# A two-layer graph network: ScalarE fetches 14 edge tiles row by row from its own DMA queue

## What was changed

The code that fetches tiles by rows is made into a class `ByRow`, with `rows0` and `rows1` to issue, and is used twice for each layer: for SP with the same tiles and steps as before (ten and seven), and for ACT with seven more tiles in each layer. In layer 0 ACT's tile is the seventh of octets 22, 35, ... 100; its 128 rows are issued in the 26 half octets of octets 8 to 20 (then 21 to 33, and so on), five or so ahead of each half's wait for gathers. In layer 1 it is the fourth tile of groups 30, 56, ... 186, issued over 26 groups, five or so behind each relu. POOL leaves these 14 tiles out. ACT's buffers are the two halves of `hotT[:, 2]` and of `w1a` that were free. The row numbers of a tile are now read behind the wait for those of the tile before, and one semaphore counts them.

```diff
+        class ByRow:
+
+            def __init__(self, name, tiles, rows_of, numbers, ahead=None):
+                self.tiles, self.rows_of, self.numbers = tiles, rows_of, numbers
+                self.sem = ahead.sem if ahead else [sem(f"s_rows_{name}_{q}") for q in range(2)]
+                self.known = ahead.known if ahead else sem(f"s_numbers_{name}")
...
+                self.at = {step: (j, a, b) for j, (_, shares_) in enumerate(tiles) for step, a, b in shares_}
...
+        def spread(tile, first, steps):
+            return tile, [(first + i, P * i // steps, P * (i + 1) // steps) for i in range(steps)]
+
+        TAIL0, TAIL1 = ((NTILE - 1, [(o, 0, E - (NTILE - 1) * P)]) for o in (97, 202))
+        rows_sp0 = ByRow("sp", [spread((18 + 10 * j) * TO + TO - 1, 6 + 10 * j, 10) for j in range(9)] + [TAIL0],
...
+        rows_act0 = ByRow("act", [spread((22 + 13 * j) * TO + TO - 2, 14 + 26 * j, 26) for j in range(7)],
+                          lambda j: hotT[:, 2, (2 + j % 2) * D:(3 + j % 2) * D], hotT[0:1, 1, P:3 * P].bitcast(I32))
+        rows_act1 = ByRow("act", [spread((30 + 26 * j) * GT + GT - 1, 2 + 26 * j, 26) for j in range(7)],
+                          lambda j: w1a[:, 2 + j % 2, :], w1b[0:1, 2:4, :].rearrange("p a d -> p (a d)").bitcast(I32), rows_act0)
+        alone0, alone1 = ({k: (rows, j) for rows in who for j, (k, _) in enumerate(rows.tiles)}
+                          for who in ((rows_sp0, rows_act0), (rows_sp1, rows_act1)))
...
+        def row_values(eng, rows, j, r, top):
+            a, b = j % 2 * P + r, j % 2 * P + min(r + BATCH, rows.size(j))
             _, v = nc.values_load_multi_w_load_instructions(
-                numbers[0:1, a:b], engines=[eng.engine], min_val=0, max_val=top,
+                rows.numbers[0:1, a:b], engines=[eng.engine], min_val=0, max_val=top,
...
+        def rows0(eng, rows, step):
+            j, a, b = rows.at.get(step, (0, 0, 0))
+            if a == 0 and b:
+                eng.wait_ge(rows.known, 16 * (rows.loads + j + 1))
+                row_numbers(eng, rows, j + 1, src)
+                if j >= 2:
+                    eng.wait_ge(s["dv0"], 2 * (rows.tiles[j - 2][0] // TO) + 2)
+            for r in range(a, b):
+                if r % BATCH == 0:
+                    rows.held[:] = row_values(eng, rows, j, r, N - 1)
+                eng.dma_start(rows.rows_of(j)[r:r + 1, :], h0_tab[bass.ds(rows.held[r % BATCH], 1), :]).then_inc(rows.sem[j % 2], 16)
...
                 for h in range(2):
+                    rows0(eng, rows_act0, 2 * (o - WEIGHED0) + h)
                     eng.wait_ge(s_g0[o % R0][h], gathered0(o, h))
...
+            row_numbers(eng, rows_act0, 0, src)
             table_root(0)
...
             for o in range(-WEIGHED0, STEPS0):
+                if o == EARLY:
+                    eng.wait_ge(s["tab"], 32 * len(T_PIECES))
...
-                if o in issue0:
-                    rows_by_number(*issue0[o])
+                rows0(eng, rows_sp0, o)
...
+            eng.wait_ge(s["c_q"], NPAIR)
+            eng.wait_ge(s["row_st"], 16)
+            eng.wait_ge(s["st_p"], PQ_STORED)
+            row_numbers(eng, rows_act1, 0, row_tab)
             for g in range(-1, STEPS1):
                 if g + 1 < NGRP:
                     relu(g + 1)
+                rows1(eng, rows_act1, g)
```

More of the change, by code:

```diff
@@ L209, in gnn_program @@
         BATCH = 32
[L210 to L228, removed]
+        class ByRow:
[3 more added lines that the diff above has]
+                self.known = ahead.known if ahead else sem(f"s_numbers_{name}")
+                self.sent = [ahead.here(len(ahead.tiles) - 2 + (q + len(ahead.tiles)) % 2) if ahead else 0 for q in range(2)]
+                self.loads = len(ahead.tiles) if ahead else 0
+                self.held = []
+                self.at = {step: (j, a, b) for j, (_, shares_) in enumerate(tiles) for step, a, b in shares_}
+            def size(self, j):
+                return self.tiles[j][1][-1][2]
+            def here(self, j):
+                return self.sent[j % 2] + 16 * sum(self.size(i) for i in range(j % 2, j + 1, 2))
@@ new lines, in spread @@
+        def spread(tile, first, steps):
+            return tile, [(first + i, P * i // steps, P * (i + 1) // steps) for i in range(steps)]
+        TAIL0, TAIL1 = ((NTILE - 1, [(o, 0, E - (NTILE - 1) * P)]) for o in (97, 202))
+        rows_sp0 = ByRow("sp", [spread((18 + 10 * j) * TO + TO - 1, 6 + 10 * j, 10) for j in range(9)] + [TAIL0],
+                         lambda j: hotT[:, 2, j % 2 * D:(j % 2 + 1) * D], hotT[0:1, 0, P:3 * P].bitcast(I32))
+        rows_sp1 = ByRow("sp", [spread((36 + 32 * j) * GT + GT - 1, 2 + 32 * j, 32) for j in range(6)] + [TAIL1],
+                         lambda j: w1a[:, j % 2, :], w1b[0:1, 0:2, :].rearrange("p a d -> p (a d)").bitcast(I32), rows_sp0)
@@ L230, in gathered0 @@
+        assert NTILE == NT - 1 and NTILE % GT == 3 and len({k // GT for k in alone1}) == len(alone1) == 14 and len(alone0) == 17
         def gathered0(o, h):
@@ L276, in gnn_program @@
             "step scan flagsum oct rows_out masks prep baseout basein "
-            "rel_go pstep floats rel_in keys_in key16_in key_st row_no row_st preT preC wrap x_again "
+            "rel_go floats rel_in keys_in key16_in key_st row_no row_st preT preC wrap x_again "
             "stats0 sqrt0 norm0_a norm0_d norm0_p zeroed xs_pad tab tab_t tab_c tab_m tab_e "
@@ L298, in gnn_program @@
         s_xl = [sem(f"s_xrows{q}") for q in range(2)]
[L299 to L302, removed]
         s_k = [sem(f"s_keys{q}") for q in range(2)]
@@ L405, in sp_row_numbers, with row_numbers, rows1 @@
             eng.dma_start(row_tab.rearrange("(p e) -> p e", p=PB), typ_i.rearrange("p g e -> p (g e)")).then_inc(s["row_st"], 16)
-        def row_values(eng, numbers, a, b, top):
+        def row_numbers(eng, rows, j, table):
+            if j < len(rows.tiles):
+                k, n = rows.tiles[j][0], rows.size(j)
+                eng.dma_start(rows.numbers[:, j % 2 * P:j % 2 * P + n], table[k * P:k * P + n].rearrange("(a e) -> a e", a=1)
+                              ).then_inc(rows.known, 16)
+        def row_values(eng, rows, j, r, top):
+            a, b = j % 2 * P + r, j % 2 * P + min(r + BATCH, rows.size(j))
             _, v = nc.values_load_multi_w_load_instructions(
-                numbers[0:1, a:b], engines=[eng.engine], min_val=0, max_val=top,
+                rows.numbers[0:1, a:b], engines=[eng.engine], min_val=0, max_val=top,
                 skip_runtime_bounds_check_because="they are row numbers of the graph's edges, as the gathers read them")
             return v
+        def rows0(eng, rows, step):
[9 more added lines that the diff above has]
+                eng.dma_start(rows.rows_of(j)[r:r + 1, :], h0_tab[bass.ds(rows.held[r % BATCH], 1), :]).then_inc(rows.sem[j % 2], 16)
+        def rows1(eng, rows, step):
+            j, a, b = rows.at.get(step, (0, 0, 0))
+            if a == 0 and b:
+                eng.wait_ge(rows.known, 16 * (rows.loads + j + 1))
+                row_numbers(eng, rows, j + 1, row_tab)
+                if j >= 2:
+                    eng.wait_ge(s["sum1"], rows.tiles[j - 2][0] // GT + 1)
+            for r in range(a, b):
+                if r % BATCH == 0:
+                    rows.held[:] = row_values(eng, rows, j, r, N * T - 1)
+                eng.dma_start(rows.rows_of(j)[r:r + 1, :], p_rows[bass.ds(rows.held[r % BATCH], 1), :]).then_inc(rows.sem[j % 2], 16)
         def sp_x(eng):
@@ L1454, in weigh @@
                         if k in alone0:
-                            j = alone0[k]
-                            eng.wait_ge(s_a0[j % 2], rows_alone(ALONE0, j))
-                            row = row_alone0(j)
+                            rows, j = alone0[k]
+                            eng.wait_ge(rows.sem[j % 2], rows.here(j))
+                            row = rows.rows_of(j)
                         ins = eng.activation(G0[:, t, 0:D], row, ACT.Copy, scale=w_t[:, o * TO + t:o * TO + t + 1])
@@ L1629, in q_rows_out @@
                 eng.dma_start(c_rows[:, 2 * p:2 * p + 2, :], cntb[0:T, :, :]).then_inc(s["st_c"], 16)
[L1631 to L1650, removed]
+            row_numbers(eng, rows_sp0, 0, src)
             eng.wait_ge(s["tab"], 32 * len(T_PIECES))
@@ L1710, in finished @@
                 eng.dma_start(out[c * CW:(c + 1) * CW, :], o_st[0:CW, :]).then_inc(s["upd_st"], 16)
[L1712 to L1729, removed]
             eng.wait_ge(s["row_st"], 16)
-            numbers(0)
+            row_numbers(eng, rows_sp1, 0, row_tab)
             for g in range(-2, STEPS1):
@@ L1742, in f1_sp @@
                     finished(c)
-                if g in issue1:
-                    rows_by_number(*issue1[g])
+                rows1(eng, rows_sp1, g)
             eng.wait_ge(s["upd_st"], 16 * NCH + 16)
@@ L1771, in total @@
                 if n < GT:
-                    j = alone1[g * GT + n]
```

(5 more changed lines are left out.)

## What the kernel has to compute

```python
h = relu(layernorm(x))
x = x + segment_sum((h @ W0.T + b0)[src] * edge_weight[:, None], dst)       # layer 0
h = relu(layernorm(x))
m = relu(concat(h[src], h[dst]) @ W1[type] + b1[type]) @ W2[type] + b2[type]  # layer 1
agg = segment_sum(m, dst)
x = x + gru_cell(agg, h)                # W_ih, W_hh, b_ih, b_hh
```

## Where the time went without the edit

| | us |
|---|---|
| median of 3 runs (lowest to highest) | 2122.07 (2119.05 to 2122.08) |
| the profiled execution, its own time | 2122.12 |
| its span, first to last instruction | 2120.3 |
| POOL busy | 1565.8 (74%) |
| PE busy | 1265.0 (60%) |
| DVE busy | 900.6 (42%) |
| ACT busy | 571.0 (27%) |

### One profiled run, no edit

The page is one execution under the profiler, slowest core; times in us unless marked ns, Lnnn a source line. Parts: engine busy times, 40 slices in busy tenths (PEclk is TensorE's granted clock), DMA queues, the critical chain, the costliest instruction groups (busy, mean ns, idle before and its releaser), DMA issues.

```text
span 2120.3 us, 29576 instructions
## 1 busy us (share of the span) xinstructions
PE 1265.0 (60%) x6646; PEld 1082.7 (51%) x6646; DVE 900.6 (42%) x2542; ACT 571.0 (27%) x1502; POOL 1565.8 (74%) x1658
## 2 busy tenths in 40 slices
PE   2445445445445445445556777776677667677776
PEld 2433333334334334334345676666666666666665
DVE  7633232332332333233234555555555455555454
ACT  4633333333333333333231111111111111111111
POOL 6777777777777777777567777777777777777774
PEclk7566667666666666666668877888988887888887
DMA  8323323333333333323244444444444444444442
GB/s 190 95 81 89 90 78 93 87 80 90 87 81 90 89 80 91 88 80 94 67 132 110 109 109 115 116 109 111 118 110 114 115 110 116 114 111 114 114 114 61
DMA packets 179672, 214.40 MB, mean 101 GB/s; under 512 B 55311, under 2 KB 125585, under 8 KB 178992
## 3 DMA queue, kind: packets, MB, share of 16 engines
q0 software_dynamic: 52640, 107.91, 21.0%
q1 hardware_dynamic: 125608, 103.77, 16.9%
q10 hardware_dynamic: 1244, 0.79, 0.2%
HBM read 176.31 MB, written 35.99 MB: 100 GB/s over the span
## 4 chain that ended last, share of the span: by engine, by line
POOL 73%; issue 24%; PE 1%; DMA 1%; DVE 1%; ACT 0%; POOLq 0%; SPq 0%; DVEq 0%; ACTq 0%
POOL accs L1297 36%; POOL G L1673 15%; POOL edge L1673 15%; POOL g_more L1673 7%; DMA accs<-in_edge_weight_dram 0%; PE bank L1580 0%; DMA accs<-h_tab,src_t 0%; PE bank L1543 0%; PE bank L1883 0%; DMA p_tab<-hot 0%; DMA edge<-p_tab,src_t 0%; ACT accs L1458 0%; PE bank L1896 0%; PE bank L1906 0%; PE bank L1907 0%
## 5 line engine op out<-in xcount | busy, mean ns | idle before, releaser
L1297 POOL DMA_INDIRECT accs<-h_tab,src_t x765 | 722.2, 944 | 233.2 <-issue 232.6
L1872 PE MATMUL bank<-qwin,hotT 128*128 128x128 f32 x1662 | 300.1, 336 | 307.7 <-DVE hotT L1760 296.9
L1543 PE MATMUL bank<-accs 128*125 128x133 f32 x1662 | 329.3, 369 | 220.8 <-ACT accs L1458 172.5
L1543 PEld LDWEIGHTS bank<-accs 128*125 128x125 f32 x1662 | 308.5, 272 | 263.4 <-issue 127.8
L1872 PEld LDWEIGHTS bank<-qwin,hotT 128*128 128x128 f32 x1662 | 255.3, 235 | 343.0 <-DVE hotT L1760 329.5
L1673 POOL DMA_INDIRECT G<-p_tab,src_t x334 | 316.1, 946 | 122.2 <-issue 101.5
L1673 POOL DMA_INDIRECT edge<-p_tab,src_t x331 | 313.8, 948 | 100.9 <-issue 100.6
L1458 ACT ACTIVATE accs<-accs,edge 128x128 f32<-128x128 f32 x765 | 244.4, 391 | 478.9 <-DMA accs<-h_tab,src_t 478.8
L1830 ACT ACTIVATE rows<-rows 128x512 f32<-128x512 f32 x208 | 130.9, 630 | 654.5 <-DVE rows L1770 637.1
L1883 PE MATMUL bank<-hot,rows 128*128 128x128 f32 x1662 | 284.8, 329 | 1.9 <-ACT rows L1830 1.1
L1883 PEld LDWEIGHTS bank<-hot,rows 128*128 128x128 f32 x1662 | 269.2, 246 | 2.3 <-ACT rows L1830 2.3
(11 more groups left out here) (178 smaller groups left out, 1322.1 us busy)
## 6 DMA issues: line engine op xcount, KB each, us to landing
qwin<-q_tab SPq DMA_DIRECT2D x416, 64.0 KB
hotT<-h_tab SPq DMA_DIRECT2D x1162, 0.5 KB
nodew<-key_tab SPq DMA_DIRECT2D x52, 256.0 KB
nodehot<-key_tab SPq DMA_DIRECT2D x52, 256.0 KB
w1a<-p_tab SPq DMA_DIRECT2D x778, 0.5 KB
accs<-h_tab,src_t POOLq DMA_INDIRECT x765, 2.5
p_tab<-st SPq DMA_DIRECT2D x25, 224.0 KB
p_tab<-hot SPq DMA_DIRECT2D x25, 224.0 KB
```

Of the source, the lines that this page charges most:

```text
L1297: eng.indirect_dma_start(slot0(o % R0)[:, t, 0:D], None, x if o < EARLY else h0_tab, bass.IndirectOffsetOnAxis(src_t[:, k:k + 1], 0)).then ...
L1543: ins = eng.matmul(pb[SUM_BANK[o % 4]][0:CW, 0:FW], ones_of(o % HR)[:, t, :], slot0(o % R0)[:, t, :], start=t == 0, stop=t == last)
L1872: ins = eng.matmul(pb[2 + g % 2][:, t * D:(t + 1) * D], hotT[:, g % HT, t * P:(t + 1) * P], qwin[:, g % NG, t // PR, :], start=True, stop= ...
```

## A guess before measuring

POOL's own time per gather was taken to bound the kernel, 97% of the span: 2122.1 - 8.7 (layer 0) - 8.8 (layer 1) + 0 for ACT and other edits = 2104.6 us; stated range 2100 to 2115.

## Timing with the edit

Faster: a run takes 0.83% less time than it did.

The changed kernel takes 2103.64 us (median of 4 runs, 2101.27 to 2105.3), the kernel before 2121.83 beside it; the ratio is 0.9917, 95% interval 0.9902 to 0.9932, that is 17.6 us less (14.4 to 20.8; 18.2 by the two medians). The forecast was 2104.6.

What follows compares the result with a forecast made beforehand.

Steps and rivals of the forecast that it cites:

- POOL's own time sets the pace: Both layers: POOL's busy and issue time is 97% of the span; seven gathers fewer per layer save 8.7 and 8.8 us.
- A fetch on ACT costs what it costs on SP: ACT's issuing: 0.405 us a row and 2.12 us a register load, together 4.64 us an octet in layer 0.
- The dearer bound from the prologue's DMAs: Upper bound on ACT's row price from its seven prologue DMAs: 0.66 us at their mean, 0.80 at the dearest.
- The wait for gathers covers it: ACT waits 5.02 us an octet in layer 0, against 4.64 of fetching; 3.08 a relu in layer 1, against 2.32.
- The overlap: ACT in layer 0: issuing may run beside weighing, hiding up to 2.56 us an octet; none of it counted.
- The ring takes the first 41 us: Layer 0: POOL first stops when ACT is about 41 us late, 0.45 us an octet over 91 octets.
- Rival 1: ACT becomes the bound of layer 0, from 0.49 us a row with no overlap: 2266 us, or 2149; 10 in 100.
- Rival 2: Nothing gained: shared DMA engines make each gather 11 ns dearer, eating the 17.5 us: 2122 us; 8 in 100.
- Other edits at 0: SP's later row-number reads, added waits in both layers and DVE's extra instruction in layer 1: 0 us in sum.

Runs made afterwards that it cites:

- run without overlap: Changed kernel plus a wait in layer 0, so ACT's weighing so far finishes before each half octet's fetches: 2101.73 us, ratio 0.9914 to the kernel before.
- every 7th octet: Changed kernel with thirteen layer 0 tiles for ACT in place of seven, one in each 7th octet: 2234.32 us, ratio 1.0513 to the kernel before.
- every 8th octet: Changed kernel with eleven layer 0 tiles for ACT, layer 1 unchanged: 2121.56 us, ratio 0.9996 to the kernel before.
- every 9th octet: Changed kernel with ten layer 0 tiles for ACT: 2093.91 us with eleven layer 1 tiles (each 17th group), 2087.76 with fifteen (each 13th).
- the run of the cost alone: Changed kernel, but POOL also gathers the 14 tiles that ACT fetches and waits for: 2119.5 us, ratio 1.0003 to the kernel before.

## Afterwards

### Why the prediction was right

*POOL's own time sets the pace.* Shown from both sides: leaving the 14 tiles out without fetching them saves 15.9 us, fetching them without leaving them out costs nothing measurable, and the changed kernel does both. 14 x 1.25 = 17.5 lies in the interval of the result.

*A fetch on ACT costs what it costs on SP.* I took 0.405 us and 2.12 us for a load of registers; the trace after has 0.39 and 2.25. An octet needs 9.85 x 0.39 + 4 x 2.25 / 13 = 4.5 us, not 4.64: the row came out a little cheaper, the load a little dearer. The dearer bound from the prologue's DMAs was wrong as a guide; the nearest row was the same kind of transfer.

*The wait for gathers covers it.* Shown for layer 0 by the run without overlap: same time.

*The overlap.* I counted none and gave 2.56 us an octet as its most. It is there, 1.8 to 1.9 us when ACT is full. My expectation for every 7th octet used the 2.56 and missed by 104 us; with the 1.8 of that run the same sum gives 2235, measured 2234.

*The ring takes the first 41 us.* That it takes about so much is shown by every 8th octet: POOL's waits for PE begin behind 700 us, and the time is 2121.6 against 2119 worked out with the ring and 2159 without. The 41 itself rests on a row misread: the gather at 1042.44 of the earlier trace rows is not the last of the layer, two more follow, and from the last (1044.94) to PE's end near 1050.4 it is 5.4 us, not 8. A slot is then taken for 7 x 1.25 + 5.4 = 14 us, and the credit comes to 45. The runs can't tell 41 from 45.

*Rival 1's mechanism is real; its price is not, and its turning point lies too early.* A fetch costs ACT about what it costs SP (0.39 us against 0.405) and does run beside the weighing in part; in more tiles than the change has, ACT does become the bound of layer 0. Without overlap it put the limit at 5.02 + 0.45 us of issuing an octet; with 1.8 us beside the weighing it is near 7.2. Runs at 6.5 (every 9th octet) keep the gain, at 7.4 (every 8th) lose it.

*Rival 2* would have needed 11 ns more a gather. In the changed kernel it is none in either layer, in the run of the cost alone 1 and 2 ns. The reading in the prediction, that the issuer's time and not the DMA engines was short, holds: the rows moved to another issuer, and nothing else had to give.

*Other edits at 0:* the gap between the layers and the tail moved by 0.4 us and by nothing, and the run of the cost alone, which has them but for the added instructions on DVE, takes the time of the kernel before.

### What to carry to other kernels

When one engine issues without a pause and another waits for what it issues, count the second one's waits at the place in its program where the new work would stand, and price the work by the nearest instruction of the same kind in the trace. Here it was free up to that wait plus what the sequencer did ahead of the engine, and the ring behind the bound engine turned a small deficit into nothing only for as long as the stage lasts: some 41 us of credit over 91 octets is 0.45 us each. Beyond that every step loses its whole deficit. Ten tiles in layer 0 still paid 1.25 us each; with eleven, one in every 8th octet, all 18 us of the change were gone.

### What the hardware showed that I had not expected

A DMA that stands behind four ACTIVATEs in ACT's program was issued before three of them had started: at 500.61 us, with the weighings at 500.48, 500.78 and 501.07 (two) in the timeline above. The three weighings wait for nothing. The first of the four waits for gathers, and the fetches behind it stood still with it: those of the half before were out by 497.3, and the next went at 500.61.

A load of 32 registers takes 2.25 us on ACT, yet the longest took 3.69. What held it up was not tried.
